# Squares of the queries in two bf16 parts, and a new order of turns in a cross-attention kernel

## What was changed

- The squares of the queries are no longer one float32 array. ScalarE squares the queries twice, into bf16 (high part) and float32, GpSimd subtracts to get the low part in bf16, and TensorE takes sixteen bf16 matmuls with 128 columns of weights in place of eight float32 ones with 100 columns.
- The shared banks are used in the order q, q, x, x, m, m, o, o, qss, m, m; before it was q, q, m, m, x, qss, o, o, x, m, m.
- The orders in two_turns of every engine follow. On TensorE both mixed products stand together behind the first key tile of the next unit, and the squares stand behind the heads' outputs; scores wait for the query's bank to be read out.
- On the transfer queue the context's transposes come behind the key transposes of a turn one turn earlier, context loads move, and the weight chunks of the feed-forward part have two buffers each, loaded a turn ahead. The stage for weight pieces has four own slots in place of five.

The hunks that carry this (ScalarE's and the rest of VectorE's order, the chunks' buffers and the start are left out):

```diff
         for u in [] if first else range(1, UNITS, 2):
             v = u + 1
             if more_queries(u, last):
-                order += [("q", u, 0)]
-            if more_queries(u, last):
-                order += [("q", u, 1)]
-            order += [("m", u, 0), ("m", u, 1)]
+                order += [("q", u, 0), ("q", u, 1)]
             if u == UNITS - 5 and not last:
-                order += [("x", 0)]
+                order += [("x", 0), ("x", 1)]
+            order += [("m", u, 0), ("m", u, 1), ("o", v, 0), ("o", v, 1)]
             if more_queries(u, last):
                 order += [("qss", u)]
-            order += [("o", v, 0), ("o", v, 1)]
-            if u == UNITS - 5 and not last:
-                order += [("x", 1)]
             if has_mixed(v, last):
                 order += [("m", v, 0), ("m", v, 1)]
         return order
...
         last = isinstance(i, int) and i == PAIRS - 1
         k = (AT_LAST if last else AT_LOOP)[key] + len(AT_FIRST)
         return i * USES + k, k % 2
+
+    def query_use(i, u):
+
+
+        n = i * UNITS + u // 2 * 2 - 3
+        return use(n // UNITS, ("q", n % UNITS, QD - 1))[0]
 
...
         xin = sb("xin", [SQ, 2, DM], F32)
         xT_hi, xT_lo = sb("xT_hi", [P, CM, QT], BF16), sb("xT_lo", [P, CM, QT], BF16)
         qT_hi, qT_lo = sb("qT_hi", [P, 2, G, QT], BF16), sb("qT_lo", [P, 2, G, QT], BF16)
-        qsq = sb("qsq", [P, G, QT], F32)
+        qsq, qsq_split = sb("qsq", [P, TWO, QT], F32), sb("qsq_split", [P, 2 * G * QT + PAD], BF16)
+        qsq_hi, qsq_lo = (qsq_split[:, a * G * QT:(a + 1) * G * QT].rearrange("p (h q) -> p h q", h=G)
+                          for a in range(2))
         psplit = sb("psplit", [SQR, QD, 2, TWO, SKF], BF16)
...
             def turn(i, u):
 
                 last, par = i == PAIRS - 1, i % 2
-                load_chunk(i, u)
+                load_chunk(i, u, True)
                 if not last and u == 1:
-                    sp.wait_ge(nat_ready, (i * 2 + 2) * KVT)
-                    load_ctx(i + 1, 0, ctx_raw)
                     for b in range(2):
                         sp.wait_ge(xT_hi_done, i * 2 + b + 1)
                         load_x(i + 1, b, xin, x_in)
-                if not last and u == 3:
-                    sp.wait_ge(nat_ready, (i * 2 + 3) * KVT)
-                    load_ctx(i + 1, 1, ctx_raw)
-                if not last and u in (UNITS - 3, UNITS - 2):
-                    sp.wait_ge(keys_done, tile(i, u + 1, KVT - 1) + 1)
-                    turn_ctx(i + 1, u - (UNITS - 3), 1 - par)
                 if has_keys(u, last):
                     turn_keys(i, u + 2, 0), turn_keys(i, u + 2, 1), turn_keys(i, u + 2, 2)
+                if not last and u in (UNITS - 4, UNITS - 3):
+                    sp.wait_ge(keys_done, tile(i, u + 2, KVT - 1) + 1)
+                    turn_ctx(i + 1, u - (UNITS - 4), 1 - par)
                 load_pieces(i, u, 0)
                 if has_scores(u, last):
                     turn_probs(i, u + 1, 0)
...
                 b, g = v % 2, v // 2 % 2
                 if h == 0:
                     eng.wait_ge(kT_in[b], keys_turned(i, u))
+                    eng.wait_ge(shared_free, query_use(i, u) + 1)
                 if started(n - 1):
                     eng.wait_ge(exp_done, n - 1)
                 qs = slice(b * SQ, (b + 1) * SQ)
             def query_squares(i, u):
 
                 ps = shared_bank(i, ("qss", u))
-                eng.wait_ge(q_sq_done, i * (NG * QD) + ((u + 3) // 2 + 1) * QD)
+                eng.wait_ge(q_sqlo_done, i * (NG * QD) + ((u + 3) // 2 + 1) * QD)
                 for b in range(2):
                     for h in range(G):
-                        last = pe.matmul(ps[0:SQ, b * G + h:b * G + h + 1], qsq[:, h, b * SQ:(b + 1) * SQ],
-                                         ones[:, 0:1], start=True, stop=True)
+
+                        out, hi, lo = ps[:, b * G + h:b * G + h + 1], h * QT + b * SQ, (G + h) * QT + b * SQ
+                        pe.matmul(out, qsq_split[:, hi:hi + P], ones[:, 0:1], start=True, stop=False)
+                        last = pe.matmul(out, qsq_split[:, lo:lo + P], ones[:, 0:1], start=False, stop=True)
                 last.then_inc(shared_done, 1)
 
             def heads_out(i, u, k):
...
                 if qu:
                     queries(i, u, 0)
                 if su:
-                    scores(i, u + 1, 0), scores(i, u + 1, 1)
+                    scores(i, u + 1, 0)
+                if qu:
+                    queries(i, u, 1)
                 if ku:
                     keys(i, u + 2, 2)
-                if qu:
-                    queries(i, u, 1)
                 if su:
-                    scores(i, u + 1, 2)
-                mixed(i, u, 0, par)
+                    scores(i, u + 1, 1), scores(i, u + 1, 2)
+                if new_x:
+                    turn_x(i, 0)
+                if kv:
+                    keys(i, v + 2, 0)
+                if new_x:
+                    turn_x(i, 1)
+                mixed(i, u, 0, par), mixed(i, u, 1, par)
                 if su:
                     scores(i, u + 1, 3)
                 if kv:
-                    keys(i, v + 2, 0)
-                mixed(i, u, 1, par)
+                    keys(i, v + 2, 1)
+                heads_out(i, v, 0), heads_out(i, v, 1)
                 if kv:
-                    keys(i, v + 2, 1)
-                if new_x:
-                    turn_x(i, 0)
+                    keys(i, v + 2, 2)
                 if qu:
                     query_squares(i, u)
                 if i == TERN_PAIR - 1 and u == 1:
                     weight_totals(i)
-                heads_out(i, v, 0), heads_out(i, v, 1)
-                if new_x:
-                    turn_x(i, 1)
-                if kv:
-                    keys(i, v + 2, 2)
                 if sv:
                     scores(i, v + 1, 0), scores(i, v + 1, 1)
-                project(i, v, 0), project(i, v, 1)
+                project(i, v, 0), project(i, v, 1), project(i, v, 2), project(i, v, 3)
                 if sv:
-                    scores(i, v + 1, 2)
-                project(i, v, 2), project(i, v, 3)
-                if sv:
-                    scores(i, v + 1, 3)
+                    scores(i, v + 1, 2), scores(i, v + 1, 3)
                 if mv:
                     mixed(i, v, 0, par), mixed(i, v, 1, par)
                 if v == UNITS:
...
 
             def queries_square(i, u, k):
                 n, p = use(i, ("q", u, k))
+                ps = shared_ps[p][:, 0:TWO * QT].rearrange("p (h q) -> p h q", h=TWO)
                 eng.wait_ge(shared_done, n + 1)
-                act.activation(qsq[:, k * TWO:(k + 1) * TWO, :],
-                               shared_ps[p][:, 0:TWO * QT].rearrange("p (h q) -> p h q", h=TWO),
-                               ACT.Square).then_inc(q_sq_done, 1)
+                if started(i * (NG * QD) + (u + 3) // 2 * QD + k):
+                    eng.wait_ge(q_sqlo_done, i * (NG * QD) + (u + 3) // 2 * QD + k)
+                act.activation(qsq[:, :, :], ps, ACT.Square).then_inc(q_sq_done, 1)
+
+            def queries_square_hi(i, u, k):
+                n, p = use(i, ("q", u, k))
+                ps, heads = shared_ps[p][:, 0:TWO * QT].rearrange("p (h q) -> p h q", h=TWO), slice(k * TWO, (k + 1) * TWO)
+                eng.wait_ge(shared_done, n + 1)
+                act.activation(qsq_hi[:, heads, :], ps, ACT.Square).then_inc(q_sqhi_done, 1)
 
...
                 kv, sv, mv = has_keys(v, last), has_scores(v, last), has_mixed(v, last)
                 new_x = u == UNITS - 5 and not last
                 if ku:
-                    sum_keys(i, u + 2, 0), scale_keys(i, u + 2, 0), sum_keys(i, u + 2, 1)
+                    sum_keys(i, u + 2, 0), sum_keys(i, u + 2, 1)
                 if su:
-                    row_max(i, u + 1, 0), row_bias(i, u + 1, 0), row_max(i, u + 1, 1), row_bias(i, u + 1, 1)
+                    row_max(i, u + 1, 0), row_bias(i, u + 1, 0)
+                if ku:
+                    scale_keys(i, u + 2, 0)
+                if new_x:
+                    layernorm(i, 0)
+                if ku:
+                    scale_keys(i, u + 2, 1)
+                if new_x:
+                    layernorm(i, 1)
                 if qu:
                     queries_lo(i, u, 0)
+                if ku:
+                    sum_keys(i, u + 2, 2)
+                if su:
+                    row_max(i, u + 1, 1), row_sum(i, u + 1, 0), row_bias(i, u + 1, 1)
                 if i == TERN_PAIR - 1 and u == 1:
                     weight_sums()
-                if ku:
-                    scale_keys(i, u + 2, 1), sum_keys(i, u + 2, 2)
-                if su:
-                    row_sum(i, u + 1, 0)
+                if qu:
+                    queries_lo(i, u, 1)
                 if ku:
                     scale_keys(i, u + 2, 2)
                 weights_lo(pieces_of(i, u, 0))
                 if su:
-                    row_max(i, u + 1, 2)
```

(120 more changed lines are left out.)

121 lines of the change are left out of this document (62 added, 59 removed).

## The program it belongs to

```python
q = (hidden_states @ Wq).reshape(B, Sq, H, D)        # hidden_states = layernorm(x)
k = (encoder_hidden_states @ Wk).reshape(B, Skv, H, D)
v = (encoder_hidden_states @ Wv).reshape(B, Skv, H, D)
q = rmsnorm(q, gq)                                   # q * rsqrt(mean(q*q) + eps) * gq
k = rmsnorm(k, gk)
scores = jnp.einsum('bqhd,bkhd->bhqk', q, k) * scale
attn = jax.nn.softmax(scores, axis=-1)
out = jnp.einsum('bhqk,bkhd->bqhd', attn, v)
...
x = x + jnp.tanh(g_xattn[0]) * out.reshape(B, Sq, H * D) @ Wo
x = x + jnp.tanh(g_ffn[0]) * ffn(layernorm(x))       # bitlinear layers: weights -1, 0, 1 times a scale
```

## The kernel as it stood

| | before |
|---|---|
| time, median of 3 runs | 2326.5 us |
| the profiled execution, its time / its span | 2321.96 us / 2320.2 us |
| granted TensorE clock, mean | 0.984 |
| busy in the span: PE, DVE, ACT, POOL | 2209.8 (95%), 1820.5 (78%), 1612.1 (69%), 1265.4 us (55%) |

### One profiled run, no edit

The page is one execution under the profiler, slowest core; times in us unless marked ns, Lnnn a source line. Parts: engine busy times, 40 slices in busy tenths (PEclk is TensorE's granted clock), DMA queues, the critical chain, the costliest instruction groups (busy, mean ns, idle before and its releaser), DMA issues. The chain is left out here.

```text
span 2320.2 us, 45840 instructions
## 1 busy us (share of the span) xinstructions
PE 2209.8 (95%) x16338; PEld 1564.2 (67%) x16338; DVE 1820.5 (78%) x4171; ACT 1612.1 (69%) x3398; POOL 1265.4 (55%) x1623
## 2 busy tenths in 40 slices
PE   5799999999999999999999999999999999769999
PEld 3567777777777777777777777776777777524444
DVE  5888877777877777877787787777877777579996
ACT  4677777777776777777777677776777677446665
POOL 4555656565656565656667676766676655200000
PEclk9999999999999999999999999999999999989999
DMA  6777676766767677657776767677767665635655
GB/s 147 172 152 141 127 143 127 141 135 129 141 129 143 130 140 128 136 105 149 136 146 135 154 132 154 132 146 136 137 145 139 132 108 115 177 87 142 140 139 125
DMA packets 921748, 317.53 MB, mean 137 GB/s; under 512 B 864912, under 2 KB 882608, under 8 KB 921264
## 3 DMA queue, kind: packets, MB, share of 16 engines
q1 hardware_dynamic: 921520, 314.61, 67.5%
HBM read 82.09 MB, written 19.40 MB: 44 GB/s over the span
## 5 line engine op out<-in xcount | busy, mean ns | idle before, releaser
L893 DVE TENSOR_TENSOR khat<-keys_ps,krs 128x512 f32<-128x512 f32 (+1 forms) x384 | 263.6, 686 | 286.2 <-POOL krs L1175 286.2
L1181 POOL TENSOR_TENSOR ksplit<-khat,ksplit 128x512 bf16<-128x512 f32 (+1 forms) x384 | 444.6, 1159 | 70.7 <-ACT ksplit L667 68.7
L1175 POOL TENSOR_TENSOR krs<-kvar,minus_half 128x4 f32<-128x4 f32 (+1 forms) x384 | 387.1, 1008 | 32.0
L689 ACT ACTIVATE prob<-score_ps,nbias,qrs 100x361 f32<-100x361 f32 x512 | 329.1, 647 | 65.3 <-DVE nbias L911 63.6
L1172 POOL TENSOR_SCALAR kvar<-kss 128x4 f32<-128x4 f32 (+1 forms) x384 | 88.6, 231 | 513.6 <-DVE kss L883 511.4
L672 ACT ACTIVATE ksq<-keys_ps 128x512 f32<-128x512 f32 (+1 forms) x384 | 228.3, 596 | 196.2 <-PE keys_ps L25 196.2
L923 DVE SCALAR_TENSOR_TENSOR psplit<-prob,rden,psplit 100x361 bf16<-100x361 f32 x512 | 349.3, 690 | 5.5 <-ACT psplit L698 1.4
L698 ACT ACTIVATE psplit<-prob,rden 100x361 bf16<-100x361 f32 x512 | 304.1, 594 | 49.6 <-DVE rden L917 48.7
L23 PE MATMUL keys_ps<-wk_split,ctxT 128*128 128x512 bf16 (+1 forms) x768 | 294.5, 383 | 26.2 <-DMA ctxT<-nat 14.7
L901 DVE TENSOR_REDUCE nmax<-score_ps 100x1 f32<-100x361 f32 x512 | 268.2, 524 | 54.6 <-PE score_ps L25 54.1
L667 ACT ACTIVATE ksplit<-khat 128x512 bf16<-128x512 f32 (+1 forms) x384 | 240.5, 626 | 85.0 <-DVE khat L893 83.7
(11 more groups left out here) (132 smaller groups left out, 5256.7 us busy)
## 6 DMA issues: line engine op xcount, KB each, us to landing
stage<-in_ffn SPq DMA_DIRECT2D x96, 256.0 KB, 3.2
ctx_raw<-in_ctx SPq DMA_DIRECT2D x31, 256.0 KB, 3.4
xin<-in_x SPq DMA_DIRECT2D x32, 200.0 KB
res_rows<-in_x SPq DMA_DIRECT2D x32, 200.0 KB
x_rows<-res_rows SPq DMA_DIRECT2D x32, 200.0 KB
xin<-x_rows SPq DMA_DIRECT2D x25, 256.0 KB, 2.8
xres<-x_rows SPq DMA_DIRECT2D x25, 256.0 KB, 3.0
out<-xres SPq DMA_DIRECT2D x25, 256.0 KB, 2.0
```

The costliest lines, as they stand in the source:

```text
L689: act.activation(prob[:, h, :], score_ps[h % 2][0:SQ, 0:SK], ACT.Exp, bias=nbias[:, b, h:h + 1], scale=qrs[:, v // 2 % 2, r:r + 1], accum_ ...
L893: dve.tensor_tensor(khat[0:KV[t], k, :].rearrange("p (h d) -> p h d", h=G), keys_ps[k][0:KV[t], :].rearrange("p (h d) -> p h d", h=G), rs, ...
L1175: pool.tensor_tensor(krs[0:KV[t], k, :], kvar[0:KV[t], k, :], minus_half[0:KV[t], 0:G], ALU.pow).then_inc(krs_done, 1)
L1181: pool.tensor_tensor(ksplit[0:KV[t], t, 1, :], khat[0:KV[t], (u + t) % 2, :], ksplit[0:KV[t], t, 0, :], ALU.subtract).then_inc(k_lo_done, 1)
```

## Measured

New time over old: 0.9831, so faster.

The changed kernel takes 2286.12 us (median of 4 runs, 2284.01 to 2288.84) against 2324.98 us for the kernel before in the same comparison: a ratio of 0.9831, 95% interval 0.9812 to 0.985, so 38.9 us less. The profiled execution took 2286.81 us with a span of 2285.0 us, 35.2 us less than the span before.

The account below looks back on a forecast made before the run. The prediction took TensorE to bound the loop. From 2326 us it took 43 us for the squares and about nothing for the waits, giving 2283 us; it predicted 2284 us, range 2252 to 2325 us.

Parts of the forecast that it names:

- the saving: Query squares on TensorE: bf16 records of 35 to 50 ns in place of 84 ns, 43 us saved in the sum.
- Both have room and lie off the path: ScalarE and GpSimd: 128 more squarings (about 503 ns each, 64 us) and 128 subtractions fit without delaying the kernel.
- A microsecond taken off TensorE's own stream should come off the time, if the other engines keep up.: Loop where the change acts: TensorE, busy 494.46 and 488.85 of 500 us, bounds it, so its saved work shortens the time.
- About nothing for the waits.: At the heads' outputs: 19.2 us of old waits mostly go, 15 to 20 us of new waiting comes.
- The way to a slower kernel: Heads' outputs wait about 1 us in 64 steps for VectorE's low part: 64 against 43 us, 2347 us; chance of slower 0.14.

## Looking back

### Why the prediction came out near, and where its steps were wrong

The forecast was 2284 us (its sum gave 2283) and the kernel took 2286.1. So near a hit is luck: two terms of the sum, the saving and the waits, were wrong in opposite directions and nearly cancelled.

**What gained.** The main cause is TensorE's own work, and a new order in which its saving is not waited away. A set of query squares fell from 1.35 to 0.40 us of its stream, 61 us over 64 sets: sixteen float32 records that started 84 ns apart became sixteen bf16 ones that start 25 ns apart. The forecast named this mechanism and took 43 us for it, with 35 to 50 ns for a bf16 record: that term was mis-sized by 18 us. The forecast held the weight load to pace them, and its own record did shrink: 168 ns in float32 with 100 columns, 125 ns in bf16 with 100 columns (the scores' loads), and 96 ns in bf16 with 128. The Trainium skill's page "TensorE: Matmul & The Clock Gate", in "Weight-path perf modes — Fast Weight Load (FWL) and DoubleRow", says that the fast load is on for 128 weights of a type other than FP32; the three durations agree with it. That the padding to 128 columns earns the 25 ns is not shown, as no run had bf16 squares of 100 columns. The same page, under "Wait — 56ns, not 53.3ns?", gives about 25 ns as the smallest distance of two matmuls' starts; the 25 ns here agree.

**"Both have room and lie off the path"**, of the added work on ScalarE and GpSimd. This held in the new order. The second squaring took 0.50 us on ScalarE and the subtraction, for which the forecast had no price, 1.04 us on GpSimd; the engines were busy for 72% and 60% of the span, and TensorE waited for the squares' low part once, 2.2 us.

**"A microsecond taken off TensorE's own stream should come off the time, if the other engines keep up."** The condition decided everything, and the forecast did not test it. With the bf16 squares alone, in the old order, the kernel took 2341.0 us: slower than before, although the same 61 us of work were gone. In the old order the squares stood between the mixed products and the heads' outputs, and were the time in which VectorE read the shared banks out; shortened, they left TensorE waiting there, 82.1 us in place of 32.3, and the mean granted clock fell from 0.984 to 0.975. VectorE itself was hardly later: it finished the low part of the mixed rows 0.1 us later a step (median). With VectorE's low part of the mixed rows moved forward, 22 us of that came back (2319.1 us). The new order alone, with float32 squares, took 2331.0 us, so within the new order the bf16 squares are worth 45 us. Neither half is a gain; the squares save the work, and the order lets the saving through. How much hangs on the read-out's place shows in the changed kernel with that low part moved behind three other operations of VectorE: 2332.0 us, the whole gain undone with no instruction added.

**"About nothing for the waits."** This step failed. It held that the waits of the heads' outputs for the squares' bank and for the new x, 19.2 us, would mostly go since neither stands in front of the heads' outputs any more, and that 15 to 20 us would appear in front of the heads' outputs for the mixed rows. The squares' bank did go (11.6 us to none). The new x did not: turned in front of the mixed rows, it holds both banks that they need, and 15 waits of about 2.3 us make 34.1 us in place of 8.9. With the x turned around the heads' outputs again, and the rest of the change kept, the kernel took 2259.7 us, so the placing that the change chose for it costs 26 us. The 15 to 20 us did not come: TensorE's recorded waits there are 2.6 us in the loop. It is close all the same. In all 64 steps the heads' outputs start within 0.2 us of the low part's end (1009.39 and 1009.54 us in one step), and 0.28 us (median) after the matmul ahead of them, where key matmuls start 0.22 us apart. That makes an estimated 4 us more in 64 steps, which the wait records do not show, since the matmul records overlap. A third term was not seen at all: the turned probabilities, for which TensorE waited 18.8 us in place of 5.3. Apart from one wait of 5.8 us these are 17 waits of 0.2 to 1.7 us, behind three transposes of the context in the queue. With these transposes back in their old place the wait was 5.9 us, but the next context came later and the kernel took 2303.0 us. Idle time grew by some 22 us in all (110 to 140, less 8 us for missing records).

**The way to a slower kernel**, about 1 us of waiting for the mixed rows in each of the 64 steps, 2347 us, did not happen, but it is real: with the low part of the mixed rows read out later (behind a bias, a low part of probabilities and a reciprocal as well as the row maximum that the forecast named) TensorE waited 55.2 us for it, and the kernel took 2332.0 us.

The sum as measured, in the two profiled executions: 59 to 61 us less work, 22 us more idle time and some 2 us more to the clock make 35 to 37 us less span; 35.2 were measured. What each of the other parts of the new order brings (the squares behind the heads' outputs, the two mixed products together, the earlier loads) was not tried one by one. With bf16 squares in the old order and the low part read out early, 30.5 us of waits for the squares' bank were left; that the squares' new place behind the heads' outputs is what removes them is argued from the wait tables only.

### What to carry to other kernels

Where two engines alternate on few PSUM banks, ask of every product that is to be shortened what else its time was covering: in this kernel, work taken out of the stretch between a bank's producer and the next product that needs it turned into waiting unless the read-out came earlier too. So look first at the reading engine's order, and put the read-out that releases a bank in front of anything that waits for a third engine (22 us and 46 us here), and do not let one product hold all the banks that the next one needs (26 us here). A faster cheap product and a new order can each be a loss and together a gain, so test them together before one is thrown away.

### What was not expected of the hardware

Sixteen weight loads of 128 bf16 columns with one-column matmuls run at one per 25 ns, though the record of a load lasts 96 ns and that of the matmul 163 ns. Two bf16 products are thus over three times as fast here as one float32 product (0.40 against 1.35 us a set).

Short waits can cost twice. In the kernel with bf16 squares in the old order TensorE waited 0.76 us until 995.81 and 1.71 us until 998.07, and its windows show what follows (us, PE busy, granted clock, DMA share, GB/s):

```profile
995.00:1000.00 5.00, 2.53 (x29) 0.81 0.37 69
1000.00:1005.00 5.00, 5.00 (x38) 0.84 0.66 99
1005.00:1010.00 5.00, 5.00 (x53) 1.00 0.12 25
```

For part of those 10 us the clock was at its lower level, 1.2 GHz, in place of 2.4: the heads' outputs' matmuls start 0.17 us apart from 998.2 to 1001.4, and 0.09 us apart behind that. In the changed kernel a wait of 2.18 us until 736.45 was followed by a clock of 0.74 between 737 and 742, while the equal wait until 976.31 left the clock at 1.00. By the estimate (1 - mean granted clock) x span, the kernel with bf16 squares in the old order lost some 21 us more to the clock than the kernel before. The Trainium skill's page "TensorE: Matmul & The Clock Gate", in "A second HAM failure mode: psum-queue depth-cycling", tells of a kernel whose short idle times between groups, from cycling through PSUM banks, made the clock swing between its two levels; the windows above agree. The sum of idle time alone does not set the loss: over the profiled executions the mean clock was 0.986 at 114 us and 0.975 at 167, but 0.980 at 175.
